# One full B·C product per tile with its rows sorted by DMA, and the token scatters split in two

## What was changed

`head` makes one unsorted product of B and C (128x128) in place of four. VectorE copies it beside x and dt, so the rows that go through DRAM are 704 columns wide instead of 576, and the product comes back with sorted sources; a new step `mask` picks the targets of each level and masks them, six small products of 64x64 per tile, after waiting for the sorted rows. ScalarE's step `sort` is gone. The decays `E` have two buffers. GpSimd scatters 8 of the 16 token tiles, then makes the sources and own-token terms of tile 0, then scatters the other 8. At the end the products `fin`, of which GpSimd made half, are all VectorE's, and their order and that of the loads before them differ.

```diff
-RW_X = DIN + HEADS
+RW_X = P + DIN + HEADS
+X_AT, DT_AT = P, P + DIN
+FIRST_ROWS = TILES // 2
-FIN_PARTS = [("DVE", 0, 0, GT), ("DVE", 1, 0, 2), ("POOL", 1, 2, GT), ("POOL", 2, 0, GT)]
+FIN_PARTS = [("DVE", 0, 0, GT), ("DVE", 1, 0, GT), ("DVE", 2, 0, GT)]
...
-        steps += [("head", t + 1, 0)] * (t + 2 < TILES)
+        steps += [("head", t + 1, 0)] * (t + 2 < TILES) + [("mask", 0, 0)] * (t == 0)
...
-    if u % GT == SORT_AT and conv:
-        steps.append(("sort", t // GT + 1, 0))
...
-        steps.append(("turn", t + 1, 0))
+        steps += [("mask", t + 1, 0), ("turn", t + 1, 0)]
...
                 sp.wait_ge(a_moved, a_of("head", t))
+                sp.wait_ge(d_moved, d_of("head", t))
                 sp.dma_start(xr_dram[t], XS[par][:, SUF, :]).then_inc(rows_out, 16)
...
-            for t in range(TILES):
-                pool.indirect_dma_start(
-                    out=xs_dram, out_offset=bass.IndirectOffsetOnAxis(ap=POS[:, t:t + 1], axis=0),
-                    in_=XN[:, t, :], in_offset=None).then_inc(scattered, 16)
-
+            def scatter_rows(lo, hi):
+
+                for t in range(lo, hi):
+                    pool.indirect_dma_start(
+                        out=xs_dram, out_offset=bass.IndirectOffsetOnAxis(ap=POS[:, t:t + 1], axis=0),
+                        in_=XN[:, t, :], in_offset=None).then_inc(scattered, 16)
+
+            scatter_rows(0, FIRST_ROWS)
             pool.wait_ge(da_ready, 1)
...
                 if kind == "turn" and t == 0:
                     sources(0)
                     own_tokens(0)
+                    scatter_rows(FIRST_ROWS, TILES)
...
-                    pe.wait_ge(bc_sorted, q + 1)
                     bank = bank_d(d)
-                    for j in range(PAIRS):
-                        nc.tensor.matmul(bank[:, j * P:(j + 1) * P], lhsT=BC[:, 0, j, t % GT, :],
-                                         rhs=BC[:, 1, j, t % GT, :], start=True, stop=True)
-                    nc.tensor.matmul(bank[:, DIAG:], lhsT=XBC[q % 2][:, HB, cols_of(t)],
+                    nc.tensor.matmul(bank[:, 0:P], lhsT=XBC[q % 2][:, HB, cols_of(t)],
                                      rhs=XBC[q % 2][:, HB + 1, cols_of(t)], start=True, stop=True).then_inc(d_written, 1)
...
                         pe.wait_ge(x_scaled, slots_before(t) + 1 + j)
+                        pe.wait_ge(masked, 2 * (t * PAIRS + j + 1))
...
-                    tt(GM[par][:, NEAR:], bank[:, DIAG:].rearrange("p (q o) -> p q o", o=2)[:, :, 1],
-                       CONST[:, C_NEAR, 0:HALF], ALU.mult)
-                    tt(GM[par][:, 0:NEAR], bank[:, :], CONST[:, C_MASK:C_MASK + PAIRS + 1, :].rearrange("p m t -> p (m t)"),
-                       ALU.mult).then_inc(d_moved, 1)
+                    nc.vector.tensor_copy(XS[par][:, SUF, 0:P], bank[:, 0:P])
+                    tt(GM[par][:, DIAG:DIAG + P], bank[:, 0:P], CONST[:, C_ID, :], ALU.mult)
+                    tt(GM[par][:, NEAR:], bank[:, 0:P].rearrange("p (q o) -> p q o", o=2)[:, :, 1],
+                       CONST[:, C_NEAR, 0:HALF], ALU.mult).then_inc(d_moved, 1)
+                if kind == "mask":
+
+                    if t == 0:
+                        dve.wait_ge(gm_zeroed, 1)
+                    for j in range(PAIRS):
+                        dve.wait_ge(rows_in[par][j], 32 * (t // 2 + 1))
+                        for half, lev in enumerate(levels_of(j)):
+                            rows = slice(half * HALF, (half + 1) * HALF)
+                            at = j * P + half * HALF
+                            g = XS[par][rows, j, 0:P].rearrange("p (q o m) -> p q o m", o=2, m=1 << lev)[:, :, 1, :]
+                            allowed = CONST[rows, C_MASK + j, half * HALF:(half + 1) * HALF]
+                            tt(GM[par][rows, at:at + HALF].rearrange("p (q m) -> p q m", m=1 << lev), g,
+                               allowed.rearrange("p (q m) -> p q m", m=1 << lev), ALU.mult).then_inc(masked, 1)
```

More of the change, by code:

```diff
@@ L136 @@
 CHUNKS = {"rank": (2, 0), "conv": (0, 1), "flush": (0, 0), "pair": (3, 0), "head": (1, 1), "norm": (0, 0),
-          "sort": (0, 0), "mid": (0, PAIRS + 2), "turn": (1, 0), "tail": (1, 0),
+          "mask": (0, 0), "mid": (0, PAIRS + 2), "turn": (1, 0), "tail": (1, 0),
           "tx": (1, 0), "gu": (0, 2), "dn": (1, 0), "fy": (0, 0),
@@ L141 @@
 AHEAD = 4
-SORT_AT = 2
 SQ_BY_PE = [TILES - 3, TILES - 2]
@@ L147 @@
 SCALE_ORDER = [0, 2, 1]
-FIN_PARTS = [("DVE", 0, 0, GT), ("DVE", 1, 0, 2), ("POOL", 1, 2, GT), ("POOL", 2, 0, GT)]
[L149 to L152, removed]
+FIN_PARTS = [("DVE", 0, 0, GT), ("DVE", 1, 0, GT), ("DVE", 2, 0, GT)]
+TAIL_STEPS = {("sum", LAST - 2): [("bring", 0, 0)],
+              ("tail", LAST - 2): [("bring", 1, 0)],
+              ("head", LAST + 1): [("bring", 2, 0)],
+              ("sum", LAST - 1): [("bring", 3, 0)],
+              ("tail", LAST - 1): [("rn", 0, 0)],
+              ("head", LAST + 2): [("bring", 4, 0)],
+              ("pair", LAST + 2): [("bring", 5, 0)],
+              ("sum", LAST): [("bring", 6, 0)],
               ("turn", LAST + 2): [("head", LAST + 3, 0)],
-              ("norm", LAST + 1): [("bring", 4, 0), ("bring", 5, 0)],
-              ("sum", LAST + 1): [("bring", 6, 0)],
-              ("tail", LAST + 1): [("load", g, 0) for g in (0, 2, 3, 1)],
+              ("tail", LAST + 1): [("load", g, 0) for g in (0, 2, 1, 3)],
               ("norm", LAST + 2): [("scale", g, 0) for g in SCALE_ORDER],
               ("tail", LAST + 2): [("rn", 1, 0), ("rn", 2, 0)],
-              ("sum", LAST + 3): [("fin", 0, 0), ("fin", 2, 0), *(("last", LAST + c, 0) for c in range(FIN))],
-              ("tail", LAST + 3): [("rn", 3, 0), ("last", LAST + FIN, 0), ("fin", 1, 0)]}
+              ("sum", LAST + 3): [("fin", 0, 0), ("fin", 2, 0), ("fin", 1, 0), *(("last", LAST + c, 0) for c in range(FIN))],
+              ("tail", LAST + 3): [("rn", 3, 0), ("last", LAST + FIN, 0)]}
 RN_TILES = [(0, LAST), (LAST, LAST + 2), (LAST + 2, LAST + 3), (LAST + 3, LAST + 4)]
@@ L217, in schedule @@
     first = [("conv", 0, i) for i in ORDER]
-    steps = first[:5] + [("sort", 0, 0)] + first[5:6] + [("rank", 0, 0)] + first[6:9] + [("head", 0, 0), ("pair", 0, 0)] + first[9:] + [
+    steps = first[:6] + [("rank", 0, 0)] + first[6:9] + [("head", 0, 0), ("pair", 0, 0)] + first[9:] + [
         ("flush", 0, ORDER[-1]), ("turn", 0, 0)]
@@ L313, in mixer_moe_kernel @@
         XS = [flat[:, 0:XSLOTS * RW_X].rearrange("p (l c) -> p l c", l=XSLOTS) for flat in XS_FLAT]
-        DT2 = [flat[:, SUF * RW_X + DIN:] for flat in XS_FLAT]
-        E = part(XSLOTS * P).rearrange("p (l c h) -> p l c h", l=XSLOTS, c=2)
+        DT2 = [flat[:, SUF * RW_X + DT_AT:] for flat in XS_FLAT]
+        E = [part(XSLOTS * P).rearrange("p (l c h) -> p l c h", l=XSLOTS, c=2) for _ in range(2)]
         ETOT = [part(P).rearrange("p (c h) -> p c h", c=2) for _ in range(2)]
@@ L319, in mixer_moe_kernel @@
         SQS = part(P)
-        BC_FLAT = part(2 * PAIRS * GW)
-        BC = BC_FLAT.rearrange("p (w j c n) -> p w j c n", w=2, j=PAIRS, c=GT)
         W1 = [part(HALF) for _ in range(2)]
@@ L395, in mixer_moe_kernel @@
             "acc_made taps_done tanh_done carry_chain conv_chain")
-        e2_ready, x_scaled, s1_ready, y0_ready, bc_sorted, rows_out = sems(
-            "e2_ready x_scaled s1_ready y0_ready bc_sorted rows_out")
+        e2_ready, x_scaled, s1_ready, y0_ready, rows_out, gm_zeroed, masked = sems(
+            "e2_ready x_scaled s1_ready y0_ready rows_out gm_zeroed masked")
         w1_ready, yd_made, yn_made = sems("w1_ready yd_made yn_made")
@@ L598, in sp_step @@
                     sp.dma_start(LG if g == FIN else ZG[g], rows).then_inc(g_back[g], 16)
-                if kind == "last" and t == LAST:
-                    store_fin(0)
-                    store_fin(2)
+                if kind == "fin":
+                    store_fin(t)
                 if kind == "last" and t == LAST + FIN - 1:
@@ L605, in sp_step @@
                     store_last(TILES - 1, TILES)
-                if kind == "fin" and t == 1:
-                    store_fin(1)
             for s in STEPS[FIRST:]:
@@ L621, in _ @@
             ins.then_inc(zero_made, 1)
+            for par in range(2):
+                ins = nc.gpsimd.memset(GM[par][:, 0:DIAG], 0.0)
+            ins.then_inc(gm_zeroed, 1)
             nc.gpsimd.memset(MHALF[:, :], -0.5)
@@ L655, in scaled @@
                 def scaled(slot):
-                    rows = XS[par][:, slot, 0:DIN].rearrange("p (a h) -> p a h", a=HD)
+                    rows = XS[par][:, slot, X_AT:X_AT + DIN].rearrange("p (a h) -> p a h", a=HD)
                     nc.gpsimd.tensor_tensor(
@@ L662, in sources @@
                 if keeps(t):
-                    nc.gpsimd.tensor_tensor(out=E2[par][:, SUF, :], in0=E[:, SUF, par, :], in1=heads_of(DT, t),
+                    nc.gpsimd.tensor_tensor(out=E2[par][:, SUF, :], in0=E[t // 2 % 2][:, SUF, par, :], in1=heads_of(DT, t),
```

(20 more changed lines are left out.)

## The computation

```python
xn = layernorm(x)
# mixer: in-projection, causal conv of 4 taps, silu, then a decayed attention over time
proj = xn @ in_proj_w.T                      # gate | x, B, C | dt
xBC = silu(conv(xBC)); dt = softplus(dt + dt_bias)
y = ssd(x * dt, dt * A, B, C) + D * x        # y[t] = sum_{s<=t} (C[t].B[s]) decay(s..t) x[s] dt[s]
y = rmsnorm(y * silu(gate)) * norm_w
s = y @ out_proj_w.T
# experts: each token goes to the expert with the largest sigmoid(x @ router_w)
g = silu(max_prob * ((silu(xn @ gate_w[e]) * (xn @ up_w[e])) @ down_w[e]))
out = x + s * g
```

## Where the time went without the edit

| | |
|---|---|
| time, median of 3 runs | 429.35 us (429.28 to 431.88) |
| the profiled execution | 430.01 us, span in the trace 428.2 us |
| busy | PE 371.6 us (87%), DVE 304.4 (71%), POOL 223.4 (52%), ACT 190.0 (44%) |
| DMA | 81.46 MB, 190 GB/s over the span |

### Profiler output for the unedited kernel

The page is one execution under the profiler, slowest core; times in us unless marked ns, Lnnn a source line. Parts: engine busy times, 40 slices in busy tenths (PEclk is TensorE's granted clock), DMA queues, the critical chain, the costliest instruction groups (busy, mean ns, idle before and its releaser), DMA issues. The chain is left out here.

```text
span 428.2 us, 7094 instructions
## 1 busy us (share of the span) xinstructions
PE 371.6 (87%) x2274; PEld 303.5 (71%) x2274; DVE 304.4 (71%) x613; ACT 190.0 (44%) x472; POOL 223.4 (52%) x283
## 2 busy tenths in 40 slices
PE   0988667688989999998999999998999999999850
PEld 0654254447778888777789869787787899999740
DVE  4747775879865577979665759979564667476886
ACT  1144946272454544372555543561544442543420
POOL 3200378974471471908383623709291563858962
PEclk9999959969999999999999999999999999999966
DMA  8880136962356655554676627654667666977755
GB/s 263 295 223 0 38 131 197 291 217 100 91 194 211 188 187 177 205 127 143 236 225 226 199 98 246 205 155 147 221 205 208 181 219 204 311 240 200 217 190 197
DMA packets 56597, 81.46 MB, mean 190 GB/s; under 512 B 5136, under 2 KB 34832, under 8 KB 56560
## 3 DMA queue, kind: packets, MB, share of 16 engines
q1 hardware_dynamic: 54688, 75.88, 56.7%
q0 software_dynamic: 1872, 5.13, 3.2%
HBM read 64.44 MB, written 16.56 MB: 189 GB/s over the span
## 5 line engine op out<-in xcount | busy, mean ns | idle before, releaser
L1110 PEld LDWEIGHTS BANK<-ARENA 128*128 128x128 f32 x736 | 85.1, 192 | 13.2 <-ACT ARENA L911 7.5
L1110 PE MATMUL BANK<-ARENA 128*128 128x128 f32 x736 | 86.3, 275 | 6.1 <-DVE ARENA L1165 6.1
L657 POOL TENSOR_TENSOR ARENA<-ARENA 128x512 f32<-128x512 f32 x62 | 80.2, 1302 | 3.8
L1004 PE MATMUL BANK<-ARENA,W_MAIN 128*128 128x512 f32 x160 | 77.0, 622 | 4.7 <-DVE ARENA L1262 3.8
L733 POOL DMA_INDIRECT gate_rows<-ARENA x23 | 22.8, 992 | 105.8 <-DVE ARENA L1367 80.0
L1243 DVE SCALAR_TENSOR_TENSOR ARENA<-BANK,CONVC,ARENA 128x511 f32<-128x511 f32 (+2 forms) x72 | 53.8, 748 | 32.2 <-ACT ARENA L784 17.9
L1004 PEld LDWEIGHTS BANK<-ARENA,W_MAIN 128*128 128x128 f32 x160 | 30.3, 198 | 37.5 <-issue 31.3
L1165 DVE TENSOR_TENSOR ARENA<-ARENA,BANK 128x256 f32<-128x256 f32 (+1 forms) x110 | 49.3, 448 | 5.7 <-POOL ARENA L709 1.1
L1057 PE MATMUL BANK<-ARENA 128*128 128x128 f32 x384 | 47.3, 277 | 5.6 <-POOL ARENA L657 3.8
L1057 PEld LDWEIGHTS BANK<-ARENA 128*128 128x128 f32 x384 | 45.6, 192 | 8.3 <-issue 5.2
L1165 DVE TENSOR_TENSOR BANK<-BANK,ARENA 128x512 f32<-128x512 f32 x62 | 42.9, 692 | 5.5 <-ACT ARENA L959 3.8
(11 more groups left out here) (131 smaller groups left out, 597.3 us busy)
## 6 DMA issues: line engine op xcount, KB each, us to landing
ARENA<-source_rows SPq DMA_DIRECT2D x96, 144.0 KB, 3.2
ARENA<-in_w_gate SPq DMA_DIRECT2D x23, 512.0 KB, 4.2
ARENA<-in_w_up SPq DMA_DIRECT2D x23, 512.0 KB, 5.3
ARENA<-in_w_down SPq DMA_DIRECT2D x23, 512.0 KB, 6.2
source_rows<-ARENA SPq DMA_DIRECT2D x16, 288.0 KB, 3.7
ARENA<-in_x SPq DMA_DIRECT2D x8, 512.0 KB, 5.8
ARENA<-x_by_expert SPq DMA_DIRECT2D x23, 129.0 KB, 6.2
ARENA<-gate_rows SPq DMA_DIRECT2D x4, 512.0 KB, 6.0
```

The lines of the kernel that those rows point to most:

```text
L657: nc.gpsimd.tensor_tensor(out=rows, in0=E2[par][:, slot, :].unsqueeze(1).to_broadcast([P, HD, HEADS]), in1=rows, op=ALU.mult).then_inc(x_s ...
L1004: ins = nc.tensor.matmul(bank[:, :], lhsT=W_MAIN[:, k, i * P:(i + 1) * P], rhs=XNT[:, k, t * GW:(t + 1) * GW], start=(k == 0), stop=(k == ...
L1110: ins = nc.tensor.matmul(bank[:, f * P:(f + 1) * P], lhsT=WEXP[:, slot, at:at + P], rhs=FXT[par][:, j, :], start=(j == 0), stop=(j == DK - 1))
```

## On the chip

Run time went up by 3.3%.

The kernel after takes 443.19 us (median of 4 runs, 441.73 to 443.95) against 429.31 us before (4 runs, 425.53 to 431.88): a ratio of 1.0326, 95% interval 1.0245 to 1.0408. It is slower; 428.5 us had been predicted, within 421 to 437. The profiled execution took 443.47 us, with a span of 441.2 us.

A forecast was written before the change was run, and what follows sets the result against it. TensorE was taken to set the pace from about 90 to 400 us. The sum was 429.35 - 10 (TensorE) + 2.5 (VectorE) + 6.5 (start) = 428.5 us, with 421 to 437 in 8 of 10 cases.

The forecast's parts named there:

- TensorE saves 10 us in its bound stretch: From about 90 to 400 us, dropping the sorted products of some 12 heads takes about 10 us off the path.
- The start loses 6 to 7 us, because the experts' loads wait for the last scatter: At the start, late scatters land near 85 us, TensorE's first expert transposes come at about 87, moving everything 6 to 7.
- VectorE's added work costs 2 to 3 us: In the bound stretch, more small VectorE operations, 1 to 2 us a tile, put 2 to 3 us on the path.
- The end is even: At the end, VectorE multiplies more without GpSimd beside it, but the last store is smaller: no net change.
- The way to be slower, VectorE as the bound in the tiles with convolutions, 436 us: Late rows and GpSimd's traffic stall VectorE, the 10 us stay, the late start too: about 436 us; no separate chance given.

## Review

### Why the prediction was wrong

The main cause of the slowdown, 443.2 us against 429.3, is the six small mask products per tile that VectorE now makes between the sorted rows and TensorE's matmul. They took 44.1 us of VectorE's time; with them left out (the matmuls then get zeros for the six levels), all else as in the kernel after, it took 427.3 us, 15.9 us less. The second cause is the split of the scatters: alone in the kernel before it cost 1.15% (0.5 to 1.8%), about 5 us.

The forecast was a sum: 10 us off TensorE, 2.5 us back for VectorE's added work, 6.5 us lost at the start, nothing at the end. Its terms add up to 428.35 us, not quite the 428.5 that was written; nothing hangs on that.

**TensorE saves 10 us in its bound stretch.** Right. With all scatters in front, the old order of the last loads and the masks at the end of the preceding tile's steps (425.5 us), TensorE went from 0.8 us ahead of the kernel before at 105 us to 11.6 us ahead at 390 us.

**The start loses 6 to 7 us, because the experts' loads wait for the last scatter.** Right in mechanism and nearly in size: the transposes, forecast at about 87 us, came at 89.6 instead of 79.8, and 5.2 us of it remained behind. With all scatters in front again the transposes came at 82.1 us and the kernel took 436.3 us, 1.1% less by ratio.

**VectorE's added work costs 2 to 3 us.** This step failed, in size and in place: leaving the mask products out won 15.9 us. The work was estimated at 1 to 2 us a tile, and only 2 to 3 us in all were put on the path, though VectorE's queue was called 86% full. In the traces it grew by 42.2 us, 2.6 us a tile (six masks 44.1, copies 4.6 and the two masks that read PSUM 7.9, instead of 14.4 for the two masks before). And what they cost was set by what stands behind them in VectorE's list. Tile 7 is the last of the first of two sequences of 8 tiles, so its sum of squares follows directly on its own steps, behind the masks of tile 8. TensorE has nothing else to do before that sum: it waited 4.2 us, then ran part of the next convolution at half clock (granted clock 0.94 over 245 to 300 us, where before it was 1.00), and at 282 us waited 1.9 us again. With the masks only moved to the end of the preceding tile's steps this loss of 8 us went, and the kernel took 434.9 us; the masks then took 35.2 us.

Why they took so long the traces show: six of them took 1.46 us where GpSimd multiplied nothing beside them, 2.44 us with 1.46 us of GpSimd's products beside them, 4.23 with 4.01 and 5.04 with 4.96. In the kernel after, a single mask product with no GpSimd product beside it took at most 0.22 us, the longest of all 1.32 us, and each of the 36 that took over 0.4 us ended within 0.09 us after a GpSimd product had ended. At 1.46 us for six, VectorE's work would have grown by some 1.3 us a tile, by an estimate from the numbers above: the price per tile would have held. Both inputs of a mask product lie in SBUF; VectorE's products that read a PSUM bank kept their 0.69 us (693 ns after, 692 before). The Trainium skill, "SBUF — State Buffer", section "SBUF: two separate sides", says that VectorE, with two SBUF inputs, and a GpSimd instruction that reads SBUF share a pair of ports as "an exclusive lock, not a bandwidth split", so that the second to come waits out a whole instruction. The trace agrees: the long mask products end when a GpSimd product does, and the longest, 1.32 us, is about as long as one GpSimd product of 128x512 (1.30 us).

**The end is even.** This failed too: it was put at nothing, for the last products, and the loss came ahead of those. The finishing products themselves were even: from the last tile's gate product to VectorE's last addition it was 13.6 us before and 13.0 after. But between 390 us and the last tile the kernel lost 9 us. The loads of mixer rows now stood ahead of the last down weights, which went out at 393.1 us instead of 385.9; TensorE waited 4.7 us for the weights and then ran at half clock. With the mask products left out this wait was still 3.8 us; with the old order of these loads alone it was 2.6 us and the time 439.6 us, a gain that the intervals do not separate from none. And the masks of tile 15 held TensorE 2.9 us; the row write of tile 15 went out at 397.4 us instead of 387.0, as VectorE's list puts the copy of that tile's product behind the masks of tile 14, which waited 2.6 us for sorted rows.

With the sizes measured, 10.8 us saved, 5.2 lost at the start and 15.9 for the masks, the sum would be about 439.6 us, an estimate; the 3.6 us that are left are not assigned by any run, and the order of the last loads, which the forecast put at nothing, may be in them.

**The way to be slower, VectorE as the bound in the tiles with convolutions, 436 us.** GpSimd's traffic was rightly suspected. Late rows played a small part: in front of the masks VectorE waited 4.5 us for them, over the whole kernel. And those tiles kept their gain: from 105 to 247 us TensorE was busy 136.1 of 142 us, VectorE 120.4. The masks' losses fell where TensorE has no other work to go on with, behind tile 7 and at the last tile.

What stays open: with scatters, last loads and masks all moved the kernel took 425.5 us, 0.5% under before, though TensorE was 11.6 us ahead at 390 us. Behind that it lost 2.3 us to the wait for the down weights and 4.0 to the masks of tile 15; no run tried to win these back.

### What to carry to other kernels

Price a moved operation not by its busy time alone but by what stands behind it in the in-order list of its engine, above all at seams (a sequence's end, the last tile), where nothing fills the gap. Small products with both inputs in SBUF were dear on VectorE while GpSimd multiplied: here six took 1.5 to 5 us depending on what GpSimd did, so look what runs beside them. And when a queue is split so that one user starts earlier, look who waits for its last entry.

### What the runs showed of the hardware that was not expected

The price of one 64x64 product on VectorE, on average over six, went from 0.24 us (1.46 us for six) to 0.84 us (5.04 for six) with GpSimd's products beside it. GpSimd's scatters did not have this effect: six masks at 83.41 us took 1.47 us with 1.15 us of scatters beside them. TensorE's wait of 4.72 us for the down weights cost more than itself: the granted clock behind it was at its lower level (1.2 GHz), the next product of eight instructions took 3.75 us instead of 1.98 and the 24 behind it 3.86 instead of 2.84. Behind the wait of 2.60 us, with the old order of the last loads, the eight took 1.97 us.
